# Two expert stages and a linear attention: from three blocks to one, with the two sequences a layer apart

## The diff under test

The two expert stages and the linear attention become lists of step functions (`moe_steps`, `linear_steps`), with the same operations as before, and one block (`opening_stage`) calls them. In PSUM the expert steps of a sequence use that sequence's own four banks (4u to 4u + 3), as the attention steps already did; before, the two sequences shared the banks of the chunks and of the mask. Layer 0 of the first sequence's attention is interleaved with the second sequence's expert chunks. Each of five loop steps then does layer l - 1 of the second sequence and layer l of the first. The second sequence's last layer is interleaved with the first sequence's norm and routing in the second expert stage, and the second sequence's norm and routing with the first sequence's chunks. The block that cleared the expert semaphores is gone (their counts go on), the attention's semaphores are cleared at the end of GpSimd's list, and of the filler matmuls those at the attention's start and in the second expert stage's front are gone; those of the loop (9 in each step, and 9 before the odd last layer) and the others stay.

```diff
-        def bank(u): return psum[:, 3 + u, 0:W]
-        def onehot_bank(u): return psum[0:EXPERTS, 3 + u, W:2 * W]
-        def gate_ps(s): return psum[:, 5 + s, 0:W]
-        def up_ps(s): return psum[:, 5 + s, W:2 * W]
-        MASK = psum[:, 7, 0:W]
+    def bank(u): return psum[:, 4 * u, 0:W]
+    def onehot_bank(u): return psum[0:EXPERTS, 4 * u, W:2 * W]
+    def gate_ps(u, s): return psum[:, 4 * u + 1 + s, 0:W]
+    def up_ps(u, s): return psum[:, 4 * u + 1 + s, W:2 * W]
+    def mask_ps(u): return psum[:, 4 * u + 3, 0:W]
+
+    def steps_before(t): return 6 * (t // GROUPS)
...
+    def add_to_x(dve, s):
+
+        settle(dve, y_ready, unit(LAYERS, s) + 1)
+        nc.vector.tensor_tensor(x[:, rows_of(s), :], x[:, rows_of(s), :], y[:, rows_of(s), :], ALU.add).then_inc(x_done, 1)
+        settle(dve, x_done, s + 1)
...
+def opening_stage(k, follow, mem):
...
+    with nc.Block() as block:
+        @block.tensor
+        def _(pe):
...
+            m.up(pe, 0, 1, 0)
+            m.spread_mask(pe, 0, 1, 0)
+            m.up(pe, 0, 1, 1)
+            m.down(pe, 0, 1, 0)
+            m.spread_mask(pe, 0, 1, 1)
+            m.up(pe, 0, 1, 2)
+            m.down(pe, 0, 1, 1)
+            m.spread_mask(pe, 0, 1, 2)
+            a.transpose_h(pe, 0, 0)
+            m.up(pe, 0, 1, 3)
+            pe.wait_ge(k.pack_loaded["lin"], 16)
+            a.project_q(pe, 0, 0)
+            a.project_k(pe, 0, 0)
+            m.down(pe, 0, 1, 2)
+            m.spread_mask(pe, 0, 1, 3)
+            a.project_v(pe, 0, 0)
+            m.down(pe, 0, 1, 3)
+            a.project_qo(pe, 0, 0)
+            a.product_G(pe, 0, 0)
+            a.product_out(pe, 0, 0)
+
+            for l in range(1, LAYERS):
+                keep_warm(k, pe, a.hT_ps(1), WARM["lin_layer"])
+                a.transpose_h(pe, l - 1, 1)
+                a.transpose_h(pe, l, 0)
+                a.project_q(pe, l - 1, 1)
+                a.project_k(pe, l - 1, 1)
+                a.project_q(pe, l, 0)
+                a.project_k(pe, l, 0)
+                a.project_v(pe, l - 1, 1)
+                a.project_qo(pe, l - 1, 1)
+                a.project_v(pe, l, 0)
+                a.project_qo(pe, l, 0)
+                a.product_G(pe, l - 1, 1)
+                a.product_G(pe, l, 0)
+                a.product_out(pe, l - 1, 1)
+                a.product_out(pe, l, 0)
+
+            keep_warm(k, pe, a.hT_ps(1), WARM["lin_layer"])
+            a.transpose_h(pe, LAYERS - 1, 1)
+            a.project_q(pe, LAYERS - 1, 1)
+            a.project_k(pe, LAYERS - 1, 1)
+            a.project_v(pe, LAYERS - 1, 1)
+            m.transpose_h(pe, 1, 0)
+            a.project_qo(pe, LAYERS - 1, 1)
+            m.gate(pe, 1, 0)
+            a.product_G(pe, LAYERS - 1, 1)
+            a.product_out(pe, LAYERS - 1, 1)
+            m.transpose_scaled(pe, 1, 0)
+            m.up(pe, 1, 0, 0)
+            m.spread_mask(pe, 1, 0, 0)
+            m.up(pe, 1, 0, 1)
+            m.transpose_h(pe, 1, 1)
+            m.down(pe, 1, 0, 0)
...
+        @block.vector
+        def _(dve):
...
+            m.add_result(dve, 0, 0)
+            settle(dve, m.x_done, 1)
+            a.outer_statistics(dve, 0)
+            m.hidden(dve, 0, 1, 0)
+            a.outer_apply(dve, 0)
+            a.statistics(dve, 0, 0)
+            a.mean(dve, 0, 0)
+            m.hidden(dve, 0, 1, 1)
+            a.normalize(dve, 0, 0)
+            m.hidden(dve, 0, 1, 2)
+            a.max_q(dve, 0, 0)
+            a.max_k(dve, 0, 0)
+            a.inverse_q(dve, 0, 0)
+            dve.wait_ge(k.pack_loaded["lin"], 16)
+            a.scale_WO(dve, 0, 0)
+            m.hidden(dve, 0, 1, 3)
+            a.inverse_k(dve, 0, 0)
+            m.add_result(dve, 0, 1)
+            settle(dve, m.x_done, 2)
+            a.outer_statistics(dve, 1)
+            a.scale_q(dve, 0, 0)
+            a.outer_apply(dve, 1)
+            a.statistics(dve, 0, 1)
+            a.add_out(dve, 0, 0)
+
+            for l in range(1, LAYERS):
+                a.mean(dve, l - 1, 1)
+                a.statistics(dve, l, 0)
+                a.mean(dve, l, 0)
+                a.normalize(dve, l - 1, 1)
+                a.normalize(dve, l, 0)
...
+                a.add_out(dve, l - 1, 1)
+                a.statistics(dve, l, 1)
+                a.add_out(dve, l, 0)
+
+            a.mean(dve, LAYERS - 1, 1)
+            a.add_to_x(dve, 0)
+            a.normalize(dve, LAYERS - 1, 1)
+            m.row_statistics(dve, 1, 0)
+            a.max_q(dve, LAYERS - 1, 1)
+            m.normalize(dve, 1, 0)
+            a.max_k(dve, LAYERS - 1, 1)
+            a.inverse_q(dve, LAYERS - 1, 1)
+            a.scale_WO(dve, LAYERS - 1, 1)
+            a.inverse_k(dve, LAYERS - 1, 1)
+            a.scale_q(dve, LAYERS - 1, 1)
+            m.choose(dve, 1, 0)
+            a.add_out(dve, LAYERS - 1, 1)
+            a.add_to_x(dve, 1)
+            m.row_statistics(dve, 1, 1)
+            m.hidden(dve, 1, 0, 0)
+            m.normalize(dve, 1, 1)
+            m.hidden(dve, 1, 0, 1)
+            m.choose(dve, 1, 1)
...
             load_stage(k, opening)
-            moe_stage(k, "moe1", opening=True)
-            linear_attention_stage(k, "lin")
-
-            k.clear("moe")
-            moe_stage(k, "moe2", follow=local)
+            opening_stage(k, local, opening)
             k.release("lin")
```

More of the change, by code:

```diff
@@ L546, in linear_attention_stage, with sb @@
-def linear_attention_stage(k, name="lin"):
+    def sb(n, shape, dtype=FP32):
+        return k.sbuf(f"{name}_{n}", shape, dtype, mem)
+    stats = sb("stats", [P, 2, GT, 6])
+    mv = sb("mv", [P, 2, GT, 2])
+    var_eps = sb("var_eps", [P, 2, GT])
+    rstd = sb("rstd", [P, 2, GT])
+    h = sb("h", [P, 2, GT, P])
+    hT = sb("hT", [P, 2, W])
+    top = sb("top", [P, 2, GT])
+    is_top = sb("is_top", [P, 2, GT, EXPERTS])
+    ranked = sb("ranked", [P, 2, GT, EXPERTS])
+    first = sb("first", [P, 2, GT])
@@ new lines, in moe_steps @@
+    logits_ready = k.sem("moe_logits_ready")
+    top_ready = k.sem("moe_top_ready")
+    tanh_ready = k.sem("moe_tanh_ready")
+    hs_ready = k.sem("moe_hs_ready")
+    hsT_in_psum = k.sem("moe_hsT_in_psum")
+    hsT_ready = k.sem("moe_hsT_ready")
+    up_done = k.sem("moe_up_done")
+    silu_ready = k.sem("moe_silu_ready")
+    hid_ready = k.sem("moe_hid_ready")
+    out_ready = k.sem("moe_out_ready")
+    front = [k.sem(f"moe_front_steps{u}") for u in range(GROUPS)]
+    su_ready = k.sem("moe_su_ready")
@@ new lines, in moe_steps, with tiles, transpose_h @@
+    mask_in_psum = k.sem("moe_mask_in_psum")
+    x_done = k.sem("moe_x_done")
+    def bank(u): return psum[:, 4 * u, 0:W]
[4 more added lines that the diff above has]
+    def steps_before(t): return 6 * (t // GROUPS)
+    def tiles(ap, u):
+        return ap[:, bass.ts(u, GT), :]
+    def transpose_h(pe, time, u):
+        t = GROUPS * time + u
+        pe.wait_ge(h_ready, t + 1)
+        for j in range(GT):
+            last = nc.tensor.transpose(bank(u)[:, j * P:(j + 1) * P], h[:, u, j, :], k.ident[:])
+        last.then_inc(hT_in_psum, 1)
@@ new lines, in gate, with transpose_scaled @@
+    def gate(pe, time, u):
+        t = GROUPS * time + u
+        pe.wait_ge(hT_ready, t + 1)
+        for j in range(GT):
+            last = nc.tensor.matmul(bank(u)[:, j * EXPERTS:(j + 1) * EXPERTS],
+                                    hT[:, u, j * P:(j + 1) * P], gate_w[:], start=True, stop=True)
+        last.then_inc(logits_ready, 1)
+    def transpose_scaled(pe, time, u):
+        t = GROUPS * time + u
+        pe.wait_ge(hs_ready, t + 1)
+        for j in range(GT):
+            nc.tensor.transpose(bank(u)[:, j * P:(j + 1) * P], hs[:, u, j, :], k.ident[:])
+        for j in range(GT):
+            last = nc.tensor.transpose(onehot_bank(u)[:, j * P:(j + 1) * P],
+                                       onehot[:, u, j, :], k.ident[:])
+        last.then_inc(hsT_in_psum, 1)
@@ new lines, in up, with spread_mask @@
+    def up(pe, time, u, c):
+        t = GROUPS * time + u
+        if c == 0:
+            if t == 0:
+                pe.wait_ge(k.pack_loaded["moe"], 16)
+                pe.wait_ge(k.sel_ready, 1)
+            pe.wait_ge(hsT_ready, t + 1)
+        nc.tensor.matmul(gate_ps(u, c % 2), wg[:, c * P:(c + 1) * P], hsT[:, u, :], start=True, stop=True)
+        nc.tensor.matmul(up_ps(u, c % 2), wu[:, c * P:(c + 1) * P], hsT[:, u, :], start=True, stop=True).then_inc(up_done, 1)
+    def spread_mask(pe, time, u, c):
+        t = GROUPS * time + u
+        nc.tensor.matmul(mask_ps(u), sel[:, c, :], maskT[:, u, :], start=True, stop=True).then_inc(mask_in_psum, 1)
@@ new lines, in down, with row_statistics @@
+    def down(pe, time, u, c):
+        t = GROUPS * time + u
+        pe.wait_ge(hid_ready, C * t + c + 1)
+        for j in range(GT):
+            last = nc.tensor.matmul(bank(u)[:, j * P:(j + 1) * P], hid[:, c % 2, j * P:(j + 1) * P],
+                                    wd[:, c, :], start=(c == 0 and j == 0), stop=(c == C - 1),
```

(294 more changed lines are left out.)

614 lines of the change are left out of this document (169 added, 445 removed).

## What the kernel has to compute

```python
def linear_attention(x, w_qkv, w_out, b_out, gamma, beta):   # x: (16, 256, 128)
    for l in range(6):
        residual = x
        h = _layernorm(x, gamma[l], beta[l])
        q, k, v = jnp.split(h @ w_qkv[l], 3, axis=-1)
        q = softmax(q, axis=1)               # over the tokens
        k = softmax(k, axis=2)               # over the features
        context = jnp.einsum('bic,bjc->bij', k, v)
        out = jnp.einsum('bic,bij->bjc', q, context)
        x = out @ w_out[l] + b_out[l] + residual
    return x

def experts(x, gate_w, w_gate, w_up, w_down):                # 8 experts, 64 hidden each
    logits = x @ gate_w.T
    top_v, sel = jnp.max(logits, axis=-1), jnp.argmax(logits, axis=-1)
    rw = jax.nn.sigmoid(top_v)
    out = jnp.zeros_like(x)
    for e in range(8):
        mask = (sel == e).astype(x.dtype)
        xs = x * (rw * mask)[:, None]
        out = out + ((xs @ w_up[e].T) * jax.nn.silu(xs @ w_gate[e].T)) @ w_down[e].T
    return out

x = x + 0.5 * experts(layernorm(x), ...)
x = x + linear_attention(layernorm(x), ...)
x = x + 0.5 * experts(layernorm(x), ...)
x = x + 0.5 * local_attention_and_ffn(layernorm(x), ...)
x = x + state_space(layernorm(x), ...)
x = x + 0.5 * local_attention_and_ffn(layernorm(x), ...)
```

## Where the time went without the edit

| | before |
|---|---|
| time, median of 3 | 512.88 us (512.83 to 514.12) |
| the profiled execution's own time | 515.89 us |
| its span on the slowest core (core 2) | 514.1 us (cores from 503.6 to 514.1) |
| TensorE matmul busy | 395.3 us (77%) |
| VectorE busy | 342.5 us (67%) |
| ScalarE busy | 252.5 us (49%) |
| GpSimd busy | 188.8 us (37%) |

### One profiled run, no edit

The page is one execution under the profiler, slowest core; times in us unless marked ns, Lnnn a source line. Parts: engine busy times, 40 slices in busy tenths (PEclk is TensorE's granted clock), DMA queues, the critical chain, the costliest instruction groups (busy, mean ns, idle before and its releaser), DMA issues. The chain is left out here.

```text
span 514.1 us, 7961 instructions; the slowest of 8 cores (503.6 to 514.1 us)
## 1 busy us (share of the span) xinstructions
PE 395.3 (77%) x2764; PEld 299.3 (58%) x2772; DVE 342.5 (67%) x837; ACT 252.5 (49%) x725; POOL 188.8 (37%) x164
## 2 busy tenths in 40 slices
PE   5889788879889688687867386857667888777795
PEld 5677677766565566545656254735345467454585
DVE  2456767646656675686644589799985965859633
ACT  1314444422246673484826546654533747358451
POOL 1013542310453615436001154366693640916301
PEclk9989999989985999999889678797989999999989
DMA  8920000000000000000000000000000000000000
GB/s 240 328 86 2 0 2 0 2 2 0 0 2 0 2 1 1 0 2 1 2 0 1 1 1 0 1 0 0 2 1 2 0 1 2 1 1 1 1 1 20
DMA packets 1047, 9.15 MB, mean 18 GB/s; under 512 B 112, under 2 KB 112, under 8 KB 752
## 3 DMA queue, kind: packets, MB, share of 16 engines
q1 hardware_dynamic: 1008, 8.65, 5.5%
HBM read 8.39 MB, written 0.26 MB: 17 GB/s over the span
## 5 line engine op out<-in xcount | busy, mean ns | idle before, releaser
L1676 POOL TENSOR_TENSOR loc_qk_sb<-loc_qk_sb,loc_by_sin_sb 128x512 f32<-128x512 f32 x32 | 44.7, 1397 | 72.7 <-DVE loc_by_sin_sb L1531 72.7
L186 PE MATMUL psum<-pack_first_sb 128*128 128x128 f32 x416 | 59.9, 303 | 9.4 <-DMA pack_first_sb<-pack_first 6.2
L186 PEld LDWEIGHTS psum<-pack_first_sb 128*128 128x128 f32 x416 | 57.9, 219 | 12.3 <-DMA pack_first_sb<-pack_first 6.2
L1186 POOL TENSOR_TENSOR ssm_read_sb<-ssm_state_sb,ssm_c_row_sb 128x512 f32<-128x512 f32 x32 | 42.4, 1326 | 54.6 <-ACT ssm_c_row_sb L1165 25.7
L1682 POOL TENSOR_TENSOR loc_inv_norm_sb<-loc_ss_sb,neg_half_sb 128x8 f32<-128x8 f32 x32 | 56.1, 1757 | 14.2 <-DVE loc_ss_sb L1540 13.7
L1651 ACT ACTIVATE loc_prob_sb<-psum,loc_neg_top_sb 128x128 f32<-128x128 f32 x128 | 45.2, 383 | 20.3 <-DVE loc_neg_top_sb L1559 20.1
L975 PE MATMUL psum<-ssm_read_sb,pack_first_sb 128*128 128x256 f32 x128 | 39.8, 443 | 4.7 <-DVE ssm_gated_sb L1057 2.5
L1549 DVE SCALAR_TENSOR_TENSOR loc_qk_sb<-loc_inv_norm_sb,loc_qk_sb 128x512 f32<-128x512 f32 x32 | 31.6, 998 | 12.7 <-POOL loc_inv_norm_sb L1682 11.4
L1389 PE MATMUL psum<-pack_loc_sb,loc_hT_sb 128*128 128x512 f32 x64 | 35.5, 667 | 3.5 <-ACT loc_hT_sb L1624 3.5
L1441 PEld LDWEIGHTS psum<-loc_kT_sb,loc_qT_sb 64*64 64x64 f32 (+1 forms) x512 | 25.8, 173 | 11.2 <-issue 7.6
L1441 PE MATMUL psum<-loc_kT_sb,loc_qT_sb 64*64 64x64 f32 (+2 forms) x512 | 31.7, 281 | 0.0
(11 more groups left out here) (206 smaller groups left out, 921.7 us busy)
## 6 DMA issues: line engine op xcount, KB each, us to landing
pack_loc_sb<-pack_loc SPq DMA_DIRECT2D x1, 4232.0 KB, 27.1
pack_lin_sb<-pack_lin SPq DMA_DIRECT2D x1, 1926.0 KB, 13.5
pack_moe_sb<-pack_moe SPq DMA_DIRECT2D x1, 768.0 KB, 7.1
pack_ssm_sb<-pack_ssm SPq DMA_DIRECT2D x1, 679.0 KB, 28.4
pack_first_sb<-pack_first SPq DMA_DIRECT2D x1, 332.0 KB, 5.0
x_sb<-x SPq DMA_DIRECT2D x1, 256.0 KB, 2.8
out<-x_sb SPq DMA_DIRECT2D x1, 256.0 KB, 2.0
```

The costliest lines, as they stand in the source:

```text
L186: k.nc.tensor.matmul(out[:, 0:P], k.ident[:], k.ident[:], start=True, stop=True)
L1186: nc.gpsimd.tensor_tensor(read[:, s], state[:, s], c_row[:, s:s + 1, :].broadcast_to([P, C, W]), ALU.mult).then_inc(read_ready, 1)
L1676: nc.gpsimd.tensor_tensor(qk[:, j, half], qk[:, j, half], by_sin[:, j, half], ALU.add)\
```

## On the chip

New time over old: 0.9887, so faster.

The changed kernel takes 507.3 us (506.19 to 507.64, 4 runs) where the kernel before, beside it, took 512.86 us (511.75 to 514.12): 5.6 us less by these medians, and a ratio of 0.9887 with a 95% interval from 0.9853 to 0.9921. The profiled execution took 507.64 us; its slowest core is core 5 with a span of 505.9 us (cores from 496.7 to 505.9). Matmuls kept TensorE busy for 385.8 us (76%), VectorE was busy for 342.0 us (68%): some filler matmuls are gone, VectorE's work is the same. Ratios here compare executions in which neither die of the chip ran slower than the other at a lower clock; some executions are left out for that, one of the changed kernel's four among them.

What follows compares the result with a forecast made beforehand. Latency and what is put beside it bound the stretch, no engine full. First layer 7.2 us earlier, paired steps unchanged, expert matmul near 106.8 instead of 114.3, about 1 us returned: some 6.5 us left, 506.5 us, between 503.0 and 511.5.

Steps and rivals of the forecast that it cites:

- The early start: First sequence's layer 0 beside the second's expert chunks: starts at 25.5 us, takes 16 instead of 14.7, ends 7.2 earlier.
- The five paired steps: Attention layers after the first sequence's first: same work and interleaving as before, 53.8 us in all, 10.8 each.
- The end: Odd layer beside second expert stage's front: 11.5 us to first expert matmul; second sequence's front among chunks returns about 1.
- the main risk: TensorE's clock in thin stretches, with less filler and two stretches of one sequence alone: could take 1 to 3 us.
- The strongest counter-case: In-order queues: paired steps stall, growing from 10.8 to 12.4 us; with lost clock 515 us; chance of slower 0.11.

## Afterwards

### Why the prediction was right

The forecast was 506.5 us against a measured 507.3; the change was forecast to save about 6.5 us in the part it touches, and the traces show 5.8 (mean over the cores of the stretch from the first expert result to the last expert add, 112.69 us before and 106.89 after).

The main cause of the gain is that the second sequence runs one layer behind the first, and this lag lets both ends of the attention overlap with the expert stages. At the start, the add that ends the first sequence's first layer comes 16.5 us behind its expert result instead of 23.2 to 23.6. The lag has a price, one attention layer of the second sequence that no longer shares its step with one of the first (the odd layer); alone it took 8.9 to 9.1 us. Beside the second expert stage it costs 1.6 us: from the first sequence's last layer to the last expert add it is 35.9 us with the odd layer inside, and 34.3 in one block without any overlap, on cores whose clock stayed up. So both overlaps are needed. The four combinations, all in one block, with the old fillers where nothing overlaps:

| start overlapped | end overlapped | ratio to the kernel before | about, us |
|---|---|---|---|
| no (layers in step) | no | 0.9959 [0.9909, 1.0009] | 510.8 |
| yes | no | 1.0078 [1.0054, 1.0102] | 516.9 |
| no | yes | 0.9994 [0.9965, 1.0022] | 512.5 |
| yes | yes (the change) | 0.9887 [0.9853, 0.9921] | 507.3 |

With the overlap at the start alone the kernel is 4 us slower than before, with that at the end alone as fast as before, and only with both is the odd layer paid for and something left. Most of those 4 us are lost clock: on the one core that kept it in the second routing the stretch took 113.2 us with the start alone, only 1.9 more than the 111.35 of the single block without overlap, which is about what the odd layer costs less the gain at the start. The single block without any overlap saved 0.9 us on the cores whose clock stayed up; the missing block boundaries are the smaller part of the gain.

Point by point (means over the cores: the first layer gained 6.8 us, the paired steps lost 0.5 and the end lost 0.5):

- *The early start was forecast to end the first layer 7.2 us earlier.* Right: before, the first sequence's expert result lay unused for 8.8 us behind the second sequence's expert chunks and the end of the block; after, the attention took it up 0.5 us later, and the first layer's add came 6.7 to 7.1 us earlier. The layer was estimated to grow from 14.7 to 16 us beside the other sequence's expert chunks; in the trace it took 16.0 (26.39 to 42.37), but that exact hit is partly luck. About 1.0 us of it is the half clock, which the forecast kept apart: with 12 filler matmuls (whose result nobody reads) added beside that layer the clock stayed up and it took 15.0.
- *The five paired steps were forecast to take 53.8 us as before.* This term was about 0.5 us too small. Four steps took 10.74 us each, as before. The first took 10.8 to 11.8, depending on the core. The cause is the clock: in the first sequence's layer 0 there is a thin stretch (34.0 to 42.4 us, TensorE busy for 4.91 of 8.40) in which it falls to half, and the filler matmuls at the head of the first paired step, 4.05 us instead of 2.17, hold up the transposes behind them. With the 12 fillers added in that stretch the step took 10.83 on all cores.
- *The end was forecast to lose about 0.7 us net* (11.5 instead of 11.8 us to the first expert matmul, and 1 us for the second sequence's norm and routing among the chunks). From the first sequence's last layer to the last expert add it was 35.3 to 35.9 us before and 35.9 after on seven cores, 37.5 on the one whose clock fell: even to 0.6 us worse on the seven. The two parts were each off a little and in opposite ways: the first expert matmul came 10.6 us after the last layer's add, and the rest took 1.3 us longer than before (25.3 instead of 24.0).
- *The clock was called the main risk, worth 1 to 3 us.* It cost about 1.7 us (105.2 us is the stretch of the cores that kept it everywhere, with the added fillers, against a mean of 106.9). What was not seen is that the price of a fall depends on what it meets. In the second expert stage with the start's overlap alone, about 14 us at half clock cost 4.5 us on five of the eight cores (34.0 us from the odd layer's add to the last expert add at full clock, 38.4 to 38.5 with the fall), and that is why this kernel came out at 516.9 us where 514 was expected; about 7 us cost 2.9 on two others. With the overlap at the end about 7 us cost 1.6 (37.5 instead of 35.9). The overlap does not prevent the fall: at that end it came on one core of eight with the change, on five with the overlap at the end alone, and on six with the added fillers. Falls of about 14 us were seen there only without the overlap; whether it keeps them short is not shown.
- *The strongest counter-case, paired steps that stall on the lagging sequence and grow to 12.4 us,* didn't come: the step with the sequences a layer apart takes 10.74 us, like the one in step. The pieces stand in the same order as before with the sequences exchanged; that this is the reason is argued, not shown.

The Trainium skill, "TensorE: Matmul & The Clock Gate", Part 1, says of the clock that "the default state is throttled, and activity releases the throttle". The traces agree: 12 fillers in the thin stretch held the granted clock at 1.00 on all eight cores, where without them it had fallen on each (0.59 to 0.83 granted in the 8.4 us from 34.0).

What stays open: why TensorE falls to half clock on one core and not on another that runs the same program, and whether a better placing of fillers keeps the 105.2 us on all cores, which wasn't tried. The change also drops the old fillers where the stages now overlap; what that alone is worth was not measured.

### What to carry to other kernels

A software lag between two independent streams buys overlap at both ends and costs one unpaired step; sum both ends and the odd step before doing one half, since either half alone may be worth nothing or less. When single cores start at different times, compare a stretch between two marks on each core, not the spans. In a latency-bound stretch count thin phases, too: what is put beside a serial phase hides time, and here it also cut what about 7 us at TensorE's half clock cost, from 2.9 us to 1.6.

### What the runs showed of the hardware

The granted clock in these stretches was 1.00 or 0.50 (2 us windows with a value between lie where it changes), and the same program gave different stretches at 0.50 on different cores of one execution: with the three stages in one block in the old order, three cores ran the second routing at half clock, five at full, 115.6 against 111.4 us. Fillers in an in-order queue cost nearly double where they are meant to help: nine took 4.05 us at half clock, with real transposes behind them, and 2.17 at full. And in the one profiled execution of each kernel, twelve fillers that removed the half clock from one thin stretch were followed, on six of eight cores, by a half clock some 60 us later, where without them only one core had it; why is not shown.
